# AdaLN block with causal linear attention: the running state is added by four full products instead of sixteen strip products

**Trace summary.** One profiled execution on the slowest core, in us unless ns is written; L12 is line 12 of the kernel. 1 busy time (PEld: TensorE's weight loads), 2 busy tenths in 40 slices (PEclk: granted clock), 3 DMA queues, 4 the chain that ended last, 5 costly groups with the idle time before them and its releaser, 6 DMA issues.

```text
span 2425.4 us, 40037 instructions
## 1 busy us (share of the span) xinstructions
PE 2387.8 (98%) x15588; PEld 2091.9 (86%) x15588; DVE 1402.4 (58%) x2728; ACT 896.4 (37%) x1698; POOL 159.3 (7%) x181
## 2 busy tenths in 40 slices
PE   5999999999999999999999999999999999999998
PEld 5899999999999999999998888888888888888887
DVE  7767676767676767676767344444444444444443
ACT  4645454545454545454543222222222222222221
POOL 3100100000000000000001000000000000000000
PEclk9999999999999999999999999999999999999999
DMA  5211111111111011111114111100111111111000
GB/s 213 100 56 36 57 35 57 35 57 35 57 34 57 32 58 34 57 36 52 41 50 140 48 35 35 35 28 6 35 35 35 35 35 35 35 35 35 13 22 35
DMA packets 56487, 115.12 MB, mean 47 GB/s; under 512 B 4352, under 2 KB 4352, under 8 KB 56192
## 3 DMA queue, kind: packets, MB, share of 16 engines
q1 hardware_dynamic: 53840, 105.14, 12.8%
q0 software_dynamic: 2608, 9.44, 1.2%
HBM read 81.01 MB, written 33.56 MB: 47 GB/s over the span
## 4 chain that ended last, share of the span: by engine, by line
PE 97%; DVE 1%; ACT 1%; DMA 0%; issue 0%; SPq 0%; DVEq 0%; ACTq 0%
PE bank L1304 29%; PE bank L1061 16%; PE bank L1313 14%; PE bank L1133 9%; PE bank L1092 7%; PE bank L1069 7%; PE bank L1110 6%; PE bank L1102 2%; PE bank L1050 1%; PE bank L1128 1%; PE bank L1078 1%; PE bank L1292 1%; PE bank L1119 1%; DMA stage_m<-in_wmod_t 0%; ACT qpad_h L538 0%
## 5 line engine op out<-in xcount | busy, mean ns | idle before, releaser
L984 DVE TENSOR_TENSOR hid<-bank,sil 128x512 f32<-128x512 f32 x192 | 132.7, 691 | 584.9 <-ACT sil L638 584.9
L638 ACT ACTIVATE sil<-bank 128x512 f32<-128x512 f32 x192 | 114.8, 598 | 775.5 <-PE bank L1304 775.5
L1110 PEld LDWEIGHTS bank<-v_rows,masked 128*128 128x128 f32 x2048 | 335.6, 191 | 16.2
L1061 PE MATMUL bank<-hh,wqkv_h 128*128 128x256 f32 x1024 | 311.9, 305 | 5.8 <-DVE hl L690 4.4
L1061 PE MATMUL bank<-hl,wqkv_h 128*128 128x256 f32 x1024 | 310.9, 304 | 0.0
L1110 PE MATMUL bank<-v_rows,masked 128*128 128x33 f32 x2048 | 303.6, 239 | 0.0
L1304 PE MATMUL bank<-g_h,wg 128*128 128x512 f32 x768 | 301.1, 392 | 0.0
L1313 PE MATMUL bank<-wd,hid_h 128*128 128x512 f32 x768 | 300.2, 391 | 0.2 <-DVE hid_l L989 0.2
L1304 PE MATMUL bank<-g_l,wg 128*128 128x512 f32 x768 | 299.4, 390 | 0.0
L1313 PE MATMUL bank<-wd,hid_l 128*128 128x512 f32 x768 | 299.0, 389 | 0.0
L1304 PE MATMUL bank<-g_h,wu 128*128 128x512 f32 x768 | 298.8, 389 | 0.0
(11 more groups left out here) (136 smaller groups left out, 4128.2 us busy)
## 6 DMA issues: line engine op xcount, KB each, us to landing
xb<-in_x SPq DMA_DIRECT2D x32, 512.0 KB, 4.1
xres<-in_x SPq DMA_DIRECT2D x64, 256.0 KB, 3.4
x_dram<-xres SPq DMA_DIRECT2D x64, 256.0 KB, 2.0
x1b<-x_dram SPq DMA_DIRECT2D x16, 1024.0 KB, 7.7
out_x<-y SPq DMA_DIRECT2D x15, 1024.0 KB, 5.1
piece<-in_w_ffn SPq DMA_DIRECT2D x32, 288.0 KB, 2.9
stage_m<-in_wmod_t SPq DMA_DIRECT2D x6, 1024.0 KB, 8.4
wg<-in_w_ffn POOLq DMA_DIRECT2D x1, 3072.0 KB, 11.1
```

The source lines that it names most:

```text
L638: act.activation(sil[:, k % 2], bank[4 + 2 * (k % 2)][:], ACT.Silu, scale=W_SCALE)\
L984: dve.tensor_tensor(hid[:, k % 2], bank[5 + 2 * (k % 2)][:], sil[:, k % 2], ALU.mult)\
L1061: last = pe.matmul(ring[b][:, s * TB:(s + 1) * TB], ws[q][:, k, s * C + g * P:s * C + (g + 1) * P], hs[q][:, k], start=(r == 0), stop=(r = ...
L1110: last = pe.matmul(bank[u][:, at_col:at_col + HV], masked[:, g, j], v_rows[:, parity, c, n * HV:(n + 1) * HV], start=False, stop=(n % (H / ...
```

**Old kernel.**

- time, median of 3 runs: 2428.33 us (2427.43 to 2428.61)
- profiled execution, its own time: 2427.43 us
- its span: 2425.4 us
- TensorE matmul busy: 2387.8 us (98%), 15588 records
- TensorE weight load busy: 2091.9 us (86%)
- VectorE busy: 1402.4 us (58%)
- ScalarE busy: 896.4 us (37%)
- chain that ended last: PE 97%, DVE 1%, ACT 1%
- granted TensorE clock: 0.996

**Computes.**

```python
q_prime = jax.nn.elu(q) + 1.0
k_prime = jax.nn.elu(k) + 1.0
kv_cumsum = jnp.cumsum(jnp.einsum('bhtd,bhte->bhtde', k_prime, v), axis=2)
context = jnp.einsum('bhtd,bhtde->bhte', q_prime, kv_cumsum)
norm = jnp.einsum('bhtd,bhtd->bht', q_prime, jnp.cumsum(k_prime, axis=2))
out = context / (norm[..., None] + EPS)
```

**Patch.**

`add_to_state` multiplies all 128 k' channels of a group with all 132 value columns of the group at once, four products in place of sixteen. Each product so also computes the blocks of one head's k' with another head's values. The state now takes 4 x 132 columns, in two PSUM banks (4 and 5). VectorE no longer spreads 33 columns over four heads while it masks: it reads the 132 columns as they are and masks out the blocks off the diagonal. The state is zeroed by two matmuls instead of one, and a count of one element, taken once near the end of the first phase, goes to bank 4 instead of bank 5.

```diff
--- before.py
+++ after.py
@@ -181,8 +181,7 @@
 
 
         bank = [ctx.enter_context(nc.psum_tensor(f"bank{b}", (P, 512), F32)) for b in range(8)]
-        state_bank = bank[4]
-        count_bank = bank[5]
+        state_bank = bank[4:6]
         ring = bank[6:8]
 
 
@@ -739,14 +738,11 @@
                         rden[:, u * half_h:(u + 1) * half_h].unsqueeze(2).broadcast_to((P, half_h, HD)), ALU.mult)
                 last.then_inc(ctx_ready, 1)
 
-            def spread_state():
-                rows = state_bank[:, 0:KC * HV].rearrange("p (g e) -> p g e", g=KC)
-                mask = head_mask[:].rearrange("p (j e) -> p j e", j=HG)
+            def mask_state():
                 for u in range(2):
-                    g = slice(2 * u, 2 * u + 2)
-                    last = dve.tensor_tensor(state[:, g].rearrange("p g (j e) -> p g j e", j=HG),
-                                             rows[:, g].unsqueeze(2).broadcast_to((P, 2, HG, HV)),
-                                             mask.unsqueeze(1).broadcast_to((P, 2, HG, HV)), ALU.mult)
+                    last = dve.tensor_tensor(state[:, 2 * u:2 * u + 2],
+                                             state_bank[u][:, 0:2 * GV].rearrange("p (g e) -> p g e", g=2),
+                                             head_mask[:].unsqueeze(1).broadcast_to((P, 2, GV)), ALU.mult)
                 last.then_inc(state_ready, 1)
 
             def ctx_low(chunk, c, from_bank):
@@ -860,7 +856,7 @@
             dve.memset(qpad_h[:].bitcast(F32), 0.0).then_inc(pad_h_cleared, 1)
             elu_sum(0, 2, 0)
             dve.wait_ge(state_zeroed, 1)
-            spread_state()
+            mask_state()
             elu_sum(0, 3, 0)
             dve.wait_ge(pad_l_cleared, 1)
             spread_low(0, 0, 0)
@@ -959,7 +955,7 @@
 
             def copy_count():
                 dve.wait_ge(count_done, 1)
-                dve.tensor_copy(count[0:1, :], count_bank[0:1, 0:1]).then_inc(count_ready, 1)
+                dve.tensor_copy(count[0:1, :], state_bank[0][0:1, 0:1]).then_inc(count_ready, 1)
 
             phase1_blocks(dve, step)
 
@@ -1114,12 +1110,9 @@
 
             def add_to_state(parity, c):
                 for g in range(KC):
-                    for j in range(HG):
-                        h = g * HG + j
-                        last = pe.matmul(state_bank[HD * j:HD * (j + 1), g * HV:(g + 1) * HV],
-                                         k_rows[:, parity, c, g, HD * j:HD * (j + 1)],
-                                         v_rows[:, parity, c, h * HV:(h + 1) * HV], start=False, stop=True,
-                                         skip_group_check=True)
+                    last = pe.matmul(state_bank[g // 2][:, (g % 2) * GV:(g % 2 + 1) * GV], k_rows[:, parity, c, g],
+                                     v_rows[:, parity, c, g * GV:(g + 1) * GV], start=False, stop=True,
+                                     skip_group_check=True)
                 last.then_inc(state_done, 1)
 
             def turn_ctx(chunk, to_bank):
@@ -1137,9 +1130,10 @@
 
             pe.wait_ge(consts_ready, 2)
 
-            pe.matmul(state_bank[:, 0:KC * HV], masked[:, 0, 0],
-                      masked[:, 0].rearrange("p j t -> p (j t)")[:, 0:KC * HV], start=True, stop=True)\
-              .then_inc(state_zeroed, 1)
+            for u in range(2):
+                last = pe.matmul(state_bank[u][:, 0:2 * GV], masked[:, 0, 0],
+                                 masked[:, 0].rearrange("p j t -> p (j t)")[:, 0:2 * GV], start=True, stop=True)
+            last.then_inc(state_zeroed, 1)
             pe.wait_ge(xn_ready, 2)
             turn_x(0, 0)
             turn_x(0, 1)
@@ -1250,7 +1244,7 @@
                 else:
 
                     pe.wait_ge(held_ready, 1)
-                    pe.matmul(count_bank[0:1, 0:1], w_held[:, 2:3], ones_row[:, 0:1], start=True, stop=True)\
+                    pe.matmul(state_bank[0][0:1, 0:1], w_held[:, 2:3], ones_row[:, 0:1], start=True, stop=True)\
                       .then_inc(count_done, 1)
                 pe.wait_ge(v_ready, 2 * i + 2)
                 if first:
```

**Effect.** The kernel now needs 0.95% more time.

The changed kernel takes 2451.33 us (2450.63 to 2451.78, 4 runs) against 2428.47 us of the kernel before (4 runs): 22.9 us more, ratio 1.0095 with a 95% interval of 1.0081 to 1.0109. It is slower, by 0.95%.

The account below looks back on a forecast made before the run. The prediction took TensorE to bound the first phase. 63 x (0.91 - 0.39) = 32.8 us more, with up to about 2 us perhaps given back at the strips, led to 2428.3 + 32 = 2460 us, range 2450 to 2467.

Parts of the forecast that it names:

- TensorE sets the end: First phase: TensorE is 97% of the chain that ended last, without idle time, so lengthening its stream lengthens the span.
- the price of the new products: Four full products per call, 8 records, priced like those of line 1102: 0.91 us, or 0.114 us a record.
- fewer columns would hardly help: 33-column products on full weights take 0.82 us for 8 records; the weight load alone puts about 0.10 us under each.
- the strips run beside each other: Old call: its 32 records start 12 ns apart though each is shown as 196 ns long, so they overlap.
- the allowance for entering and leaving the strips: Around each old call: may give back some hundredths of a microsecond per call, up to about 2 us in all.
- the price of the old call: Sixteen strip products: the next group starts 0.39 us after the first strip product, at both places of the call.
- The escape that was named: Strip products' 0.39 us hides work paid later, or waits absorb the extra; time stays at 2428 us; same 0.04.

**Why the prediction was right, and which term was too small.**

**The main cause, shown.** The 22.9 us are the price of giving up strip products that run beside each other, on TensorE, which shows no idle time between 200 and 1300 us. Sixteen products on strips of 32 weight columns were replaced by four products on 128 weight columns, 63 times. With the new banks and the new masking but the strip products kept, the kernel took 2429.49 us, the time before. With the full products cut from 132 to 33 moving columns (which leaves out three of four heads in the state) it took 2450.76 us, the time after. So neither the layout nor the three quarters of columns that are computed for nothing cost it. A float32 product on full weights takes about 0.11 us a record at either width, eight of them 0.8 to 1.0 us a call. The old form loads just as many weight columns, 32 records of 32 against 8 of 128, and with its order changed so that neighbours use the same strip it is as slow, 0.83 us a call. Only on changing strips does it take 0.39 us, and the overlap of neighbours is what the change gives up.

**Right: TensorE sets the end.** The prediction said that whatever lengthens TensorE's stream in the first phase lengthens the span. The added time around the calls, 0.31 and 0.44 us net at the two places of the call, comes to 23.6 us over 63 calls, and 22.9 us were measured. No other engine took any of it up that the times could show.

**Right, with some luck in the size: the price of the new products.** It was read from neighbours of the same shape as 0.91 us for eight records. From start to start they took 0.82 us at one place and 0.98 us at the other, each 0.07 to 0.09 us off, and the mean is 0.90 us. That fewer columns would hardly help was read as well, from full products of 33 columns at 0.82 us, and the run with 33 moving columns bore it out.

**Right: the strips run beside each other.** It was read from 32 records that start in 0.39 us though each is shown as 196 ns long. Issued strip by strip instead of changing the strip from one product to the next, the same products took 0.83 us a call and the kernel 2455.92 us, more than the changed kernel. The Trainium skill says in "TensorE: Matmul & The Clock Gate", section "Part 3: Packing small matmuls — row/col tiling", that small matmuls placed on different tiles of the array run concurrently; the order test agrees, 0.39 against 0.83 us.

**Too small: the allowance for entering and leaving the strips.** The prediction took 0.39 us as the price of the old call, counted from the start of its first strip product, and so came to 63 x (0.91 - 0.39) = 32.8 us. For entering and leaving the strips it allowed up to 2 us in all, and took 0.8 us of that off; no row was given for this term. The runs put it at 8.5 us. Ahead of each old call the first strip product started 0.20 to 0.21 us after the last full record, where a full product starts 0.11 to 0.12 us after it: 63 x 0.09 = 5.7 us. The group behind the strips was slower too, twelve output products by 0.03 us and eight records of transposes by 0.06 us: 32 x 0.03 + 31 x 0.06 = 2.8 us. The two misses in the price of the new call nearly cancel, 32 x 0.09 = 2.9 us less and 31 x 0.07 = 2.2 us more. 32.8 - 5.7 - 2.8 - 0.7 = 23.6 us. The mechanism was right and this one term was not; the measured time fell into the range by 1.3 us.

The larger part could be read in the trace of before. The last two records ahead of the strips start 0.12 us apart (680.87 and 680.99), and the first strip product only 0.20 us after them, at 681.19. The first output product behind the strips, though, looks slower than it is: the next one starts 0.34 us after it (681.58 to 681.92), where the later ones follow at 0.23 us, but behind full products this step is 0.31 us too (693.14 to 693.45).

**The escape that was named.** The strongest other way was that the 0.39 us hide work that the following stretch pays for, or that waits absorb the rest, so that both calls cost the same. There was such work, but 0.12 to 0.15 us of the 0.52 us that it needed, and most of it ahead of the call, so it lowered the loss and didn't remove it. It isn't a backlog of strip products, either: with the strip products issued twice the kernel took 2446.48 us, each call grew by 0.30 us, and the groups behind it kept their length within 0.02 us. It is paid once per visit to the strips. The Trainium skill says in "TensorEngine Tiling (Array Packing)", section "Key Properties", that a change of the tiling mode drains the engine; a price that is paid once per visit, part of it as a first strip product that starts 0.09 us late, agrees. That it is this drain was not measured by itself. Of the 0.03 and 0.06 us behind the call, 0.01 and 0.03 us also stand behind full products of 33 columns, so they aren't the strips' own; why is open.

**What to carry to other kernels.**

Fewer and larger matmuls aren't cheaper by their number. For narrow float32 products, count the weight columns that are loaded and ask whether neighbours can run beside each other. Here both forms load 1024 weight columns a call: they took 0.39 us on changing strips, 0.83 us on one strip after another, and 0.8 to 1.0 us on full weights, whether these streamed 33 or 132 columns. Keep neighbours on different strips, and visit the strips seldom with much work each time, since a visit has a fixed price, part of which stands outside the call.

To price a group, take the interval from the last record ahead of it to the start of what follows the group behind it, and compare it with the same interval around something else. The start of the group's own first record comes too late for that, and borders at modelled ends shift time between neighbours: in the chain, 0.15 to 0.20 us of the old call seemed to stand behind it, where the starts show 0.03 to 0.06 us.

**What the runs showed of the hardware that was not expected.**

- A visit to strips of 32 weight columns has a fixed price of 0.2 to 0.3 us, an estimate from the kernel with the strip products issued twice, and costs 0.30 us for each set of 16 float32 products of 33 columns. Of the fixed price 0.09 us stand ahead of the first strip product (0.20 to 0.21 against 0.11 to 0.12 us) and 0.03 to 0.06 us in the group behind it.
- The order alone of sixteen strip products is worth 0.44 us a call (0.39 against 0.83 us), 26.7 us in 63 calls, more than the change itself.
- On one and the same strip a float32 record of 33 columns takes 0.026 us, a quarter of what one on full weights takes (0.81 / 8 = 0.10 us), just as it loads a quarter of the weight columns. A weight column costs about the same in both forms as long as nothing runs beside it. Running beside each other brings a strip record down to 0.009 us.
